# Decoder layer on one core: order of weight loads in the last three head pairs, and place of the first cross-attention query preparation

## The edit

It has two parts. First, SyncE issues the query, key and value load of the eighth pair ahead of the seventh pair's output weights, and the second load of the sixth pair's ahead of the eighth's output weights; the reload is split into two functions for this. Second, the preparation of duo 0 and 1 of the cross-attention queries moves: DVE takes the statistics of duo 0 in unit 8 and weighs both duos in unit 9; GpSimd rotates duo 0 in unit 9 and duo 1 in unit 10; TensorE transposes duo 0 at the end of unit 10 and duo 1 at the end of unit 11; ScalarE copies duo 0 in unit 11. Both query factors and the low part of the sixth pair's output weights go behind the loop on GpSimd, and the DVE waits for that low part ahead of the second cross shift.

```diff
--- before.py
+++ after.py
@@ -422,22 +422,30 @@
                 sp.dma_start(xn[:, 4 + 2 * k:6 + 2 * k, :].rearrange("p t (e r) -> p (t e) r", r=R),
                              ffn_b[:, k * P:(k + 1) * P, :].rearrange("e o r -> o e r")).then_inc(ab_loaded, 16)
 
-            def reload(i, pair):
+            def reload_w(i, pair):
                 sp.wait_ge(wqk_hi_done, i * 2)
                 sp.wait_ge(wqk_lo_done, i * 2)
                 sp.wait_ge(wv_hi_done, i)
                 sp.wait_ge(wv_lo_done, i)
                 for w in range(3):
                     load_w(pair, w)
+
+            def reload_wo(i, pair):
                 sp.wait_ge(wo_hi_done, i)
                 sp.wait_ge(wo_lo_done, i)
                 load_wo(pair)
 
             with sp.Fori(1, LOOPED) as i:
-                reload(i, i)
-            for i in (SIX, SEVEN, EIGHT):
-                reload(i, i)
-            reload(SIXTH_AGAIN, SIX)
+                reload_w(i, i)
+                reload_wo(i, i)
+            reload_w(SIX, SIX)
+            reload_wo(SIX, SIX)
+            reload_w(SEVEN, SEVEN)
+            reload_w(EIGHT, EIGHT)
+            reload_wo(SEVEN, SEVEN)
+            reload_w(SIXTH_AGAIN, SIX)
+            reload_wo(EIGHT, EIGHT)
+            reload_wo(SIXTH_AGAIN, SIX)
 
             sp.wait_ge(prep_copied, len(PREP))
             for h in range(XH):
@@ -582,16 +590,14 @@
                 if j == 8:
                     lo_qk(1, SIXTH_AGAIN)
                     lo_v(SIXTH_AGAIN)
-                if j == 11:
-                    lo_o(SIXTH_AGAIN)
                 rope_add(n, j % 2)
                 normalise(n - 1, (j - 1) % 2)
-                if j == 10:
-                    queries(0)
-                    query_factor(0)
-            queries(1)
+                if j in (9, 10):
+                    queries(j - 9)
+            lo_o(SIXTH_AGAIN)
+            query_factor(0)
+            query_factor(1)
             normalise(ALL - 1, 1)
-            query_factor(1)
 
 
             def expert_rstd(d):
@@ -726,6 +732,10 @@
                     copy_v(s, u // 2)
                 if has(mode, u, 2):
                     ao_high(n - 2, ((u - 2) % 4) // 2, u % 2)
+
+            def copy_qT(d):
+                act.wait_ge(xqT_ps_done, d + 1)
+                act.activation(qT[:, duo(d), :, :], bank[7 if d < 2 else 5][:, :].rearrange("p (t k n) -> p t k n", t=2, k=KC), ACT.Copy).then_inc(xqT_copied, 1)
 
             def iteration(it, mode):
                 for u in range(4):
@@ -769,13 +779,10 @@
                     hi_v(SIXTH_AGAIN)
                 if j == 11:
                     hi_o(SIXTH_AGAIN)
+                    copy_qT(0)
                 unit(LOOPED * 4 + j, 2 * LOOPED + j // 2, j % 4, "loop")
             copy_probsT(ALL - 2)
 
-
-            def copy_qT(d):
-                act.wait_ge(xqT_ps_done, d + 1)
-                act.activation(qT[:, duo(d), :, :], bank[7 if d < 2 else 5][:, :].rearrange("p (t k n) -> p t k n", t=2, k=KC), ACT.Copy).then_inc(xqT_copied, 1)
 
             def copy_fT(d):
 
@@ -807,11 +814,10 @@
                     act.wait_ge(xproj_done, t - 1)
                 act.activation(xaoT_t[t % 2][:, :, :], bank[7][:, 0:D].rearrange("p (k n) -> p k n", k=KC), ACT.Copy).then_inc(xao_copied, 1)
 
-            copy_qT(0)
             exponentials(ALL - 1, 1)
             ao_high(ALL - 2, 1, 0)
+            copy_qT(1)
             copy_probsT(ALL - 1)
-            copy_qT(1)
             ao_high(ALL - 1, 1, 1)
             for v in range(UNITS + 1):
                 if v < UNITS:
@@ -985,6 +991,15 @@
                     if mode == "first" and u % 2:
                         prepare((2, 5)[u // 2])
 
+            def queries(d):
+                pe.wait_ge(xq_done, d + 1)
+                if d == 1:
+                    pe.wait_ge(xqT_copied, 1)
+                for t in range(2):
+                    for k in range(KC):
+                        i = pe.transpose(bank[7 if d < 2 else 5][:, t * D + k * P:t * D + (k + 1) * P], xq_t[d % 2][:, t, k * P:(k + 1) * P], ident)
+                i.then_inc(xqT_ps_done, 1)
+
             iteration(0, "first")
             with pe.Fori(1, LOOPED) as it:
                 iteration(it, "loop")
@@ -1006,15 +1021,10 @@
                         it, c, first = LAST[j // 2 - 2]
                         project_out(s - 2, it, s % 2, first)
                 attend(n - 2, s - 1, (s - 1) % 2, j % 2)
-
-
-
-            def queries(d):
-                pe.wait_ge(xq_done, d + 1)
-                for t in range(2):
-                    for k in range(KC):
-                        i = pe.transpose(bank[7 if d < 2 else 5][:, t * D + k * P:t * D + (k + 1) * P], xq_t[d % 2][:, t, k * P:(k + 1) * P], ident)
-                i.then_inc(xqT_ps_done, 1)
+                if j >= 10:
+                    queries(j - 10)
+
+
 
             def tokens(d):
 
@@ -1405,14 +1413,15 @@
                 mask_and_max(n - 1, (j - 1) % 2)
                 rope(n, 1)
                 reciprocals(n - 1, (j - 1) % 2)
+                if j == 9:
+                    query_weigh(0)
                 if j % 2 == 0:
                     add_out(s - 2, (0, 1, 0, 0, 0, 1)[j // 2])
                 ao_low(n - 2, (s - 1) % 2, j % 2)
+                if j == 8:
+                    query_stats(0)
                 if j == 9:
-                    query_stats(0)
-                    query_weigh(0)
                     query_stats(1)
-                if j == 10:
                     query_weigh(1)
 
 
@@ -1427,6 +1436,8 @@
 
             def cross_shift(v):
                 dve.wait_ge(xmax_done, v + 1)
+                if v == 1:
+                    dve.wait_ge(wo_lo_done, SIXTH_AGAIN + 1)
                 if needed(v - 3):
                     dve.wait_ge(xpT_ps_done, v - 3)
                 dve.tensor_tensor(xsc_t[v % 4][:, :, :], bank[v % 4][:, :].rearrange("p (h n) -> p h n", n=S),
```

## The program it belongs to

```python
# self-attention: 16 heads of 128, rotary, causal
qkv = layernorm(x) @ w_qkv
q = q * cos + rotate_half(q) * sin          # same for k
attn = softmax(where(causal, q @ k.T * scale, -inf))
x = x + (attn @ v) @ w_out
# cross-attention: 16 query heads of 16 on 4 key/value heads of ctx
q = rms_norm(layernorm(x), q_norm_w)        # then rotary
x = x + softmax(where(causal, q @ k.T * scale, -1e30)) @ v @ w_out.T
# low-rank expert layer, one expert of 8 per token
x = x + ffn(layernorm(x))
```

## Baseline

| | before |
|---|---|
| median of 3 runs | 367.73 us (366.63 to 368.15) |
| the profiled execution | 364.4 us, span 362.3 us |
| TensorE busy | 328.3 us, 91% of the span |
| ScalarE, DVE, GpSimd busy | 248.8, 244.5, 192.1 us |
| mean granted TensorE clock | 0.972 of full speed |
| chain that ended last | TensorE 69%, DVE 14%, GpSimd 5%, ScalarE 5%, issue 4%, DMA 2% |

### One profiled run, no edit

One profiled execution on the slowest core, in us unless ns is written; L12 is line 12 of the kernel. 1 busy time (PEld: TensorE's weight loads), 2 busy tenths in 40 slices (PEclk: granted clock), 3 DMA queues, 4 the chain that ended last, 5 costly groups with the idle time before them and its releaser, 6 DMA issues.

```text
span 362.3 us, 7871 instructions
## 1 busy us (share of the span) xinstructions
PE 328.3 (91%) x2798; PEld 281.6 (78%) x2798; DVE 244.5 (67%) x499; ACT 248.8 (69%) x631; POOL 192.1 (53%) x178
## 2 busy tenths in 40 slices
PE   0888999999999999999994999999859869999896
PEld 0676889988899889998883888999738657787786
DVE  5999886765767648667553556677825798957844
ACT  2567798887897797888856788976734457646550
POOL 5766964673675475477652755743971294132100
PEclk9999999999999999999997899999958999999899
DMA  7680020120012012002003030750000000000002
GB/s 238 158 204 1 30 89 2 30 85 2 4 31 81 0 29 87 0 29 90 2 8 110 0 118 0 94 54 2 4 0 0 2 2 2 2 3 0 0 31 87
DMA packets 23146, 15.47 MB, mean 43 GB/s; under 512 B 10696, under 2 KB 23120, under 8 KB 23120
## 3 DMA queue, kind: packets, MB, share of 16 engines
q1 hardware_dynamic: 23120, 15.13, 16.1%
HBM read 13.03 MB, written 1.05 MB: 39 GB/s over the span
## 4 chain that ended last, share of the span: by engine, by line
PE 69%; DVE 14%; POOL 5%; ACT 5%; issue 4%; DMA 2%; SPq 1%; ACTq 0%; POOLq 0%; DVEq 0%
PE banks L883 18%; PE banks L943 11%; PE banks L929 10%; PE banks L914 7%; PE banks L895 5%; PE banks L904 3%; POOL qk L502 2%; PE banks L1076 2%; PE banks L1153 2%; PE banks L1119 2%; DVE xn L1238 2%; PE banks L1092 2%; PE banks L1060 2%; DVE fhm_lo L1510 2%; PE banks L1043 1%
## 5 line engine op out<-in xcount | busy, mean ns | idle before, releaser
L502 POOL TENSOR_TENSOR qk<-cos_t,sin_t 128x512 f32<-128x512 f32 x64 | 82.2, 1285 | 78.0 <-DVE sin_t L1300 78.0
L1298 DVE TENSOR_TENSOR cos_t<-banks,cst 128x512 f32<-128x512 f32 x64 | 43.9, 686 | 41.5 <-ACT swapped L687 41.4
L694 ACT ACTIVATE expd<-masked,nmax 128x64 f32<-128x64 f32 x128 | 43.1, 337 | 15.1 <-DVE nmax L1310 14.6
L686 ACT ACTIVATE swapped<-banks 64x512 f32<-64x512 f32 x64 | 38.1, 595 | 14.4 <-PE banks L883 13.5
L1300 DVE TENSOR_TENSOR sin_t<-swapped,cst 128x512 f32<-128x512 f32 x64 | 47.4, 741 | 0.0
L914 PE MATMUL banks<-probsT,vals 128*128 128x128 f32 x256 | 36.1, 286 | 7.1 <-ACT probsT L704 7.1
L1328 DVE TENSOR_TENSOR ao_lo<-banks,ao_hi 128x512 fp32r<-128x512 f32 x32 | 22.1, 690 | 29.3 <-ACT ao_hi L716 29.2
L914 PEld LDWEIGHTS banks<-probsT,vals 128*128 128x128 f32 x256 | 32.8, 200 | 8.8 <-ACT probsT L704 8.0
L883 PE MATMUL banks<-xT_hi,wqk_hi 128*128 128x512 f32 x112 | 38.7, 428 | 1.0 <-ACT xT_hi L664 0.7
L687 ACT ACTIVATE swapped<-banks 64x512 f32<-64x512 f32 x64 | 37.8, 590 | 0.8
L883 PE MATMUL banks<-xT_lo,wqk_hi 128*128 128x512 f32 x112 | 35.6, 399 | 0.0
(11 more groups left out here) (174 smaller groups left out, 791.0 us busy)
## 6 DMA issues: line engine op xcount, KB each, us to landing
w_st<-in_L_attn_w_qkv SPq DMA_DIRECT2D x27, 256.0 KB, 3.5
wo_st<-in_L_attn_w_out SPq DMA_DIRECT2D x9, 256.0 KB, 2.7
xr<-in_x SPq DMA_DIRECT2D x4, 256.0 KB, 3.5
kblk<-kT SPq DMA_DIRECT2D x16, 64.0 KB, 3.4
out<-xn SPq DMA_DIRECT2D x8, 128.0 KB, 1.7
cx<-in_ctx SPq DMA_DIRECT2D x3, 256.0 KB, 6.4
xn<-in_L_ffn_A SPq DMA_DIRECT2D x1, 512.0 KB, 4.2
xn<-in_L_ffn_B SPq DMA_DIRECT2D x2, 256.0 KB, 5.3
```

The costliest lines, as they stand in the source:

```text
L502: pool.tensor_tensor(qk[h][i][:, :], cos_t[i][:, :], sin_t[i][:, :], ALU.add).then_inc(qk_roped[i], 1)
L686: act.activation(swapped[i][0:S, :], bk[S:P, :], ACT.Copy)
L694: i = act.activation(expd[h][:, t, :], masked[h][:, t, :], ACT.Exp, bias=nmax[h][:, t:t + 1], scale=1.0, accum_out=rsum[h][:, t:t + 1])
L1298: dve.tensor_tensor(cos_t[i][:, :].rearrange("p (b n) -> p b n", n=S), bk[:, :].rearrange("p (b n) -> p b n", n=S), cos.unsqueeze(1).to_br ...
```

## Forecast, written ahead of the run

The prediction took TensorE to set the pace through the written-out units, without a gap except in two places. Its sum was 367.7 - 7.5 - 6 = 354.2 us; it predicted 354.5 us, between 350.5 and 360.5 us.

## Timing with the edit

Change in run time: -3.5%.

| | before | after |
|---|---|---|
| median | 367.84 us (366.63 to 368.15, 4 runs) | 354.96 us (354.01 to 355.36, 4 runs) |
| ratio | | 0.9652 (95% interval 0.9622 to 0.9682) |
| the profiled execution | 364.4 us, span 362.3 us | 355.2 us, span 353.1 us |
| mean granted TensorE clock | 0.972 | 0.981 |

The kernel is 12.9 us faster, 3.5%; the forecast was 354.5 us.

What follows compares the result with a forecast made beforehand.

Steps and rivals of the forecast that it cites:

- The stall at the eighth pair's load: TensorE, from 190 us: earlier issue of the weights' load removes 5.3 us idle and 2.2 us of low clock, 7.5 us.
- The last scores: Behind unit 11, TensorE idles 3.50 us for GpSimd's last rope sums; these were estimated to come only 2.2 us earlier.
- GpSimd full with two rotations: Units 9 and 10: two rotations fill GpSimd, so the last sums were estimated to come only 2.2 us earlier.
- The copy and the clock behind it: From 265 us: the 1.57 us query copy wait goes and the clock should stay up, 3.8 us.
- the whole second place: Behind unit 11: waits for the last rope sums and query copy, plus low clock; ceiling 7.8 us, 6 us taken.
- The phase behind it moves up whole: The phase starting when the last output projection is added was to move up whole; no size of its own.
- The rival: Units 9 and 10: crowded DVE and GpSimd delay rope, TensorE idles at half clock, 369 us; same 0.03, slower 0.02.

## Review

### Why the prediction was right

The cause of the 12.9 us: the load order ended a stall of TensorE behind the eighth pair's weights, 7.7 us in the traces, and the moved query preparation took out 4.5 us between unit 10 and the last output addition. With the load order alone the kernel took 358.4 us beside 366.4, with the query part alone 363.8. (Units 0 to 11 are the written-out steps of the self-attention; duo 0 and 1 are the first two groups of cross-attention queries.)

- **The stall at the eighth pair's load, forecast 7.5 us, measured 7.67.** The forecast took 5.3 us of idle TensorE plus 2.2 us for 6 us at a clock of 0.63. Both halves are shown: in the kernel before, with ScalarE's wait for the weights left in place but TensorE's idle time filled with unused products, the clock stayed at 1.00 and the stretch came out 2.1 us shorter, which leaves 5.6 us for the wait. The mechanism was also as told: the load was issued at 182.4 instead of 189.2 us, and ScalarE's 6.32 us of waiting are gone.
- **The last scores, forecast 2.2 us earlier, measured 0.97.** This is the term that was mis-sized. The reason given, GpSimd full with two rotations, is right as far as it goes: with only the 1.3 and 0.7 us of its small jobs put back in front of the last rope sums, TensorE's wait grew from 2.08 to 3.98 us and the kernel took 357.9 us. What the estimate had no term for is DVE. Its two weighings in unit 9 took 1.95 and 2.47 us beside GpSimd's work, where one took 0.88 before with GpSimd idle; the rope products of unit 10 stood behind them, GpSimd sat idle 1.56 us for these, and duo 1's rotation with its 4.5 us then ran into unit 11. This could have been read before the change: there the second weighing already took 2.18 us, beside GpSimd's rotation of duo 0. With duo 1 back in its old place the last scores came 2.59 us earlier still, without any wait. That kernel takes away the early weighing and the rotation together, so DVE's share alone is read from the trace and not shown.
- **The copy and the clock behind it, forecast 3.8 us (6 us for the whole second place less the 2.2), measured 3.49.** The 1.57 us of waiting for the query copy went; 0.44 us more of waiting for the last probabilities came (0.86 us, before 0.42). The other 2.4 us are clock: its mean from the last scores to the last addition rose from 0.74 to 0.88. It did not stay up, though the forecast said that it should: behind the 2.08 us of waiting it was 0.79 and 0.87 over the next ten us. With that wait filled with unused products it stayed at 1.00, and the stretch was 1.61 us shorter. Up to 1 us of the 3.49 may be chance: with the load order alone and the old query code the stretch took 17.03 us instead of 18.03.
- **The phase behind it moves up whole.** To the last addition the change won 12.1 us; behind it, 2.5 us were given back between the two profiled executions, 1.62 before the router logits and 0.93 after, where TensorE's clock fell to 0.68 from 280 to 285 us and to 0.76 from 313 to 320 and the kernel before was at 1.00. The 1.62 us don't speak against the forecast: the kernel before with only its first stall filled took 42.54 us over the same stretch, close to the 42.62 of the kernel after, and the profiled execution of before with its 41.00 is the only one of eight that kept full clock there. The 0.93 us lie inside the spread of that last stage, 38.4 to 41.2 us in eight traces.
- **From 12.1 us to the measured 12.9.** The forecast of 13.5 us off came close to the median partly by luck. Its second place was 1.5 us too large (6 us, measured 4.5), and the same kernel's time moves with how often the clock is low: on one chip the runs of the kernel before lay between 363.4 us at a mean clock of 0.981 and 368.4 at 0.963, and its profiled execution (364.4 us) was one of the quick ones, that of after (355.2 us) an ordinary one. The profiles put 9.2 us between the kernels and the medians 12.9. The quick profile of before explains 1.5 us of the difference (an estimate: 42.54 us for its 41.00); for the rest no run settles which share the change causes, by leaving fewer idle gaps, and which is chance.
- **The rival.** Crowded DVE and GpSimd were to stall TensorE in units 9 to 11 and cost it the clock. They were crowded, but TensorE's clock was 1.00 from unit 10's scores to the last ones, and its only wait there was the 2.08 us ahead of the last scores. From unit 2's to unit 10's scores TensorE took 59.71 us with the new query code, and 59.71 with the old.

### What to carry to other kernels

Where one queue issues all loads in program order, a load waits behind every wait that stands ahead of it: put each load ahead of waits that have nothing to do with its own buffer, and look for the row with a long idle time ended by a DMA. A stall of a kept-busy TensorE is worth its idle time plus the low clock behind it, here 5.6 and 2.1 us. The two together were seen in the timed runs (6.9 us, 4.3 to 9.4); the clock's part alone was not (366.0 us beside 367.1). And before a stretch of unchanged code is held against a change, look at it in several traces: the odd one may be the one of before. When work is moved into a busy stretch, price it as it runs beside the engine that it meets there (the weighing of two query tiles took 0.88 us alone and 2.47 beside GpSimd), and move no more than the path needs: with duo 0 early and duo 1 in its old place the kernel took 353.6 us, no more than with both early.

### What the runs showed of the hardware

- **Idle time and the clock.** From the full 2.4 GHz TensorE's clock fell behind 5.3 us of idle time (mean 0.63 over the next 6 us) and behind 2.1 us of it (mean 0.83 over ten). Behind 3.5 us of idle time the kernel before had seven us at 0.50, the lower level, 1.2 GHz. With the gaps filled by 22 and by 8 unused products it stayed at full clock. By the Trainium skill, "TensorE: Matmul & The Clock Gate", section "What's actually happening", the gate follows how busy TensorE has been recently; the two filled gaps agree.
- **The clock behind moves on its own.** With the same code from the router logits to the end, eight traces took 38.41, 39.08, 39.09, 39.34, 40.22, 40.92, 41.20 and 41.20 us. In the 5 us that begin 9 us behind the last addition the granted clock was 1.00 in one trace and 0.57 to 0.75 in the other seven. A gain of 1.6 or 2.1 us in the middle, plain in the trace, is no larger than this spread, and in neither kernel with a filled gap did the timed runs show it.
- **DVE beside GpSimd.** DVE's weighing of a duo (two instructions, each with two inputs in SBUF) took, for duos 0 and 1, 0.87 to 0.88 us in the three cases in which GpSimd was idle through it, 0.86 where GpSimd was at work for a small part of it, and 1.95 to 2.47 us in the twelve cases beside GpSimd's own work in SBUF (eight traces). The kernel before has both; GpSimd was idle from 246.4 to 251.8 us:

```profile
248.50 0.88 DVE L1377 SCALAR_TENSOR_TENSOR xq<-xr,bn,qw_bc 128x256 f32<-128x256 f32 x2
...
255.89 2.18 DVE L1377 SCALAR_TENSOR_TENSOR xq<-xr,bn,qw_bc 128x256 f32<-128x256 f32 x2
...
256.85 1.80 POOL L527 TENSOR_TENSOR xn<-xq,cst 128x256 f32<-128x256 f32 x2
```

The timeline of the kernel after shows what ran beside the 2.47 us from 241.53:

```profile
240.86 1.41 POOL L535 TENSOR_TENSOR xn<-xq,cst 128x256 f32<-128x256 f32 x2
...
242.42 1.29 POOL L543 TENSOR_TENSOR xq<-xcos,xn 128x512 f32<-128x512 f32 x1
```

By the Trainium skill, "SBUF — State Buffer", section "SBUF: two separate sides", a DVE operation with two SBUF inputs and a GpSimd operation that reads SBUF exclude each other for a whole instruction. The rows fit that: in the kernel after GpSimd's sum kept its 1.29 us, and the longest of DVE's four instructions of unit 9 took 1.52 us, where the quickest such instruction of this kernel took 0.47. GpSimd pays too: its pair xn took 1.80 us in the rows above beside the weighing, and 1.39 later in the same trace. That the weighing is slow beside GpSimd's work is shown by eight traces; that the lock is the reason is argued from rows.
